# Tile order, bias weighing and expert numbers in the routed stages of a two-layer mixture of experts

**Profile.** One profiled execution on the slowest core, in us unless ns is written; L12 is line 12 of the kernel. 1 busy time (PEld: TensorE's weight loads), 2 busy tenths in 40 slices (PEclk: granted clock), 3 DMA queues, 4 the chain that ended last, 5 costly groups with the idle time before them and its releaser, 6 DMA issues.

```text
span 284.4 us, 8797 instructions
## 1 busy us (share of the span) xinstructions
PE 257.9 (91%) x2323; PEld 215.5 (76%) x2323; DVE 196.7 (69%) x765; ACT 165.1 (58%) x458; POOL 166.5 (59%) x209
## 2 busy tenths in 40 slices
PE   7698969999999999999988579889999999999991
PEld 7573758899899999958434348738898999999880
DVE  3897796889666666516988889847887666666335
ACT  1768475556465665654799786256464656556430
POOL 8667777777454455432635478777777454544600
PEclk9957999999999999999999999999999999999997
DMA  7799933354531101127001102251446511011165
GB/s 228 200 362 357 182 100 93 93 146 117 151 84 40 40 30 39 39 75 251 3 0 37 58 30 87 81 140 61 124 134 153 141 40 40 30 40 37 40 229 225
DMA packets 30582, 31.00 MB, mean 109 GB/s; under 512 B 5060, under 2 KB 23912, under 8 KB 30536
## 3 DMA queue, kind: packets, MB, share of 16 engines
q1 hardware_dynamic: 24928, 20.89, 26.0%
q0 software_dynamic: 4544, 9.38, 10.1%
q10 hardware_dynamic: 1064, 0.16, 0.3%
HBM read 15.90 MB, written 12.42 MB: 100 GB/s over the span
## 4 chain that ended last, share of the span: by engine, by line
PE 59%; POOL 13%; DVE 11%; DMA 7%; issue 5%; ACT 3%; SPq 1%; POOLq 0%; DVEq 0%; ACTq 0%
PE ps L1254 27%; PE ps L1140 10%; PE ps L1142 8%; PE ps L1141 6%; POOL sorted L488 5%; DMA w1raw<-routed 4%; PE ps L1234 3%; DVE bn L743 2%; POOL rstd L459 2%; ACT rows L545 2%; POOL att_r L472 2%; DMA routed<-y,xg 2%; DVE w L808 2%; POOL routed L496 1%; POOL att_r L477 1%
## 5 line engine op out<-in xcount | busy, mean ns | idle before, releaser
L593 ACT ACTIVATE h<-ps,b1T 128x128 f32<-128x128 f32 x312 | 89.2, 368 | 68.3 <-PE ps L1142 65.3
L496 POOL DMA_INDIRECT routed<-y,xg x78 | 74.9, 961 | 57.4 <-DVE y L961 48.8
L1254 PE MATMUL ps<-w,h 128*128 x624 | 89.0, 287 | 0.0
L488 POOL DMA_INDIRECT sorted<-rows,slot x64 | 65.1, 1017 | 25.2 <-issue 19.0
L1254 PEld LDWEIGHTS ps<-w,h 128*128 128x128 f32 x624 | 75.3, 191 | 2.1
L1142 PE MATMUL ps<-xgT,w 128*128 128x128 f16 x312 | 63.8, 223 | 0.0
L1140 PE MATMUL ps<-xgT,w 128*128 128x128 f16 x312 | 62.8, 223 | 0.3
L1141 PE MATMUL ps<-xgT,w 128*128 128x128 f16 x312 | 62.0, 219 | 0.0
L951 DVE CAST xgT<-ps 128x128 f16<-128x128 f32 x78 | 22.5, 288 | 31.0 <-PE ps L1142 25.3
L961 DVE SCALAR_TENSOR_TENSOR y<-ps,xg,y 128x128 f32<-128x128 f32 x78 | 27.4, 351 | 10.8 <-PE ps L1254 6.3
L1140 PEld LDWEIGHTS ps<-xgT,w 128*128 x312 | 30.1, 97 | 6.2 <-issue 2.8
(11 more groups left out here) (163 smaller groups left out, 315.3 us busy)
## 6 DMA issues: line engine op xcount, KB each, us to landing
xg<-sorted SPq DMA_DIRECT2D x78, 65.0 KB
w1raw<-routed SPq DMA_DIRECT2D x8, 512.0 KB, 6.2
w1raw<-in_L_ffn_Wfc SPq DMA_DIRECT2D x1, 2048.0 KB, 12.2
rows<-rows SPq DMA_DIRECT2D x8, 256.0 KB, 5.2
routed<-y,xg POOLq DMA_INDIRECT x78, 2.7
sorted<-pads SPq DMA_DIRECT2D x16, 65.0 KB
xs<-in_L_attn_x SPq DMA_DIRECT2D x4, 256.0 KB, 3.5
sorted<-rows,slot POOLq DMA_INDIRECT x64, 4.4
```

What stands on the lines that cost most here:

```text
L488: pool.indirect_dma_start(out=sorted_dram[layer][:, :], out_offset=bass.IndirectOffsetOnAxis(ap=slot[:, at + t:at + t + 1], axis=0), in_=r ...
L496: pool.indirect_dma_start(out=routed_dram[layer][:, :], out_offset=bass.IndirectOffsetOnAxis(ap=xgt_i[:, i, C:C + 1], axis=0), in_=y[:, i ...
L593: ins = act.activation(h[:, i % H_BUFS, at], bank(i % UP_BANKS)[:, at], ACT.Gelu_apprx_tanh, scale=un_reg, bias=b1T[:, ds(e * J + j, 1)])
L1254: ins = pe.matmul(to, h[:, i % H_BUFS, j * P:(j + 1) * P], w2f[:, ds(e * HID + j * C, C)], start=(j == 0), stop=(j == J - 1))
```

**Old kernel.**

| | us |
|---|---|
| median of 3 runs | 287.42 (285.98 to 288.4) |
| the profiled execution, its own time | 286.23 |
| its span in the trace | 284.4 |
| TensorE matmuls busy | 257.9 (91%) |
| VectorE busy | 196.7 (69%) |
| ScalarE busy | 165.1 (58%) |
| GpSimd busy | 166.5 (59%) |

**Task.**

```
x = x + 0.5 * ffn(layernorm(x))
x = x + att(layernorm(x))          # gated recurrence over time, not touched by the change
x = x + 0.5 * ffn(layernorm(x))

def ffn(x):                        # 2048 rows of 128, 8 experts, 2 chosen per row
    shared = gelu(xf @ Wfc_s + bfc_s) @ Wproj_s + bproj_s
    probs = softmax(xf @ Wr)
    topk_p, topk_i = top_k(probs, 2); topk_p /= sum(topk_p)
    gate = zeros.at[row, topk_i].add(topk_p)
    for e in range(8):
        h = gelu(xf @ Wfc[e] + bfc[e]) @ Wproj[e] + bproj[e]
        routed = routed + h * gate[:, e:e + 1]
    return shared + routed
```

**Modification.** The expert numbers are no longer packed: VectorE writes one word per tile, and TensorE and ScalarE read four words at a time, every four tiles of a stage, three tiles ahead; no shift or mask follows. ScalarE multiplies the tile's bias by the gates behind the gelu of the tile; VectorE only evicts and reads no expert numbers. TensorE's step is turn, down, up. There are three banks for the turned tiles and three buffers of xgT, and two banks for up instead of three; VectorE evicts two tiles behind instead of three.

```diff
-PACK = 8
-WORDS = 4
+READ = 4
-UP_BANKS = 3
+UP_BANKS = 2
-TURN_BANKS = (6, 5)
+TURN_BANKS = (6, 5, 7)
-Y_BANKS = (7, 3, 4)
+Y_BANKS = (2, 3, 4)
...
         def read_experts(eng, regs, layer, i):
-            if i in FIRST[0:STAGES]:
-                s = FIRST.index(i)
-                at = slice(s * WORDS, s * WORDS + -(-SIZE[s] // PACK))
+            if i < G and (i - FIRST[stage(i)]) % READ == 0:
+                s = stage(i)
+                n, at = min(READ, FIRST[s + 1] - i), s * TABLE + i - FIRST[s]
                 eng.wait_ge(experts_known, STAGES * layer + s + 1)
-                eng.load(regs[at], tile_word[0:1, at])
+                eng.load(regs[i:i + n], tile_expert[0:1, at:at + n])
 
         def expert(eng, regs, i):
-            at, bit = word(i)
-            return eng.snap((eng.snap(regs[at], min_val=0, max_val=E ** PACK - 1) >> bit) & (E - 1))
+            return eng.snap(regs[i], min_val=0, max_val=E - 1)
...
+            def weigh_bias(layer, i, e):                      # ScalarE
+                if layer or i >= U:
+                    act.wait_ge(scattered[i % U], 16 * (runs(layer, i) - 1))
+                act.activation(y[:, i % U, :], b2[:, ds(e * C, C)], ACT.Copy, scale=xgt[:, i, C + 1:C + 2]
+                               ).then_inc(bias_ready, 1)
...
                 for i in range(G):
-                    gelu(layer, i, expert(act, regs, i))
+                    e = expert(act, regs, i)
+                    gelu(layer, i, e)
+                    if i == 0 and layer == 0:
+                        act.wait_ge(bias_joined, 1)
+                    weigh_bias(layer, i, e)
                     read_experts(act, regs, layer, i + READ_AHEAD)
...
-                link(dve.scalar_tensor_tensor(tile_expert[:, 0:n], rt[:, 0, 0:n], float(E - 1), power8[:, 0:n], ALU.min,
-                                              ALU.mult))
-                    dve.tensor_reduce(tile_word[:, s * WORDS:s * WORDS + words],
+                dve.tensor_scalar(tile_expert[:, at], rt[:, 0, 0:n], float(E - 1), None, ALU.min).then_inc(experts_known, 1)
...
             def split(layer, i):
                 dve.wait_ge(xg_turned, layer * G + i + 1)
-                if i >= 2:
-                    dve.wait_ge(up_ready, layer * G + i - 1)
...
-            def evict(layer, i, e):
-                if layer or i >= U:
-                    dve.wait_ge(scattered[i % U], 16 * (runs(layer, i) - 1))
+            def evict(layer, i):
                 gate = xgt[:, i, C + 1:C + 2]
-                link(dve.tensor_scalar(y[:, i % U, :], b2[:, ds(e * C, C)], gate, None, ALU.mult))
+                dve.wait_ge(bias_ready, layer * G + i + 1)
                 dve.wait_ge(down_ready, layer * G + i + 1)
...
             def turn(layer, i):
-                else:
-                    pe.wait_ge(xgT_ready, layer * G + i - 1)
...
             def up(layer, i, e):
-                if i + 2 >= G:
-                    pe.wait_ge(xgT_ready, layer * G + i + 1)
+                pe.wait_ge(xgT_ready, layer * G + i + 1)
...
                 for i in range(G + 2):
                     if i + 2 < G:
                         turn(layer, i + 2)
+                    if i >= 2:
+                        down(layer, i - 2, e[i - 2])
                     if i < G:
                         e.append(expert(pe, regs, i))
                         up(layer, i, e[i])
-                    if i >= 2:
-                        down(layer, i - 2, e[i - 2])
                     read_experts(pe, regs, layer, i + READ_AHEAD)
```

More of the change, by code:

```diff
@@ L69 @@
 LAYERS = 2
-assert C == P and E == 8 and SIZE_MAX <= min(TABLE, PACK * WORDS)
+assert C == P and E == 8 and SIZE_MAX <= TABLE and TABLE % READ == 0
 def macaron(nc, x_in, gamma, beta, wg, bg, wc, bc, wfc_s, bfc_s, wproj_s, bproj_s, wr, wfc, bfc, wproj, bproj, out):
@@ L192, in macaron @@
         rt = sb("rt", [P, 2, SIZE_MAX])
-        tile_expert = sb("tile_expert", [P, PACK * WORDS])
-        tile_word = sb("tile_word", [P, STAGES * WORDS], I32)
-        power8 = sb("power8", [P, PACK * WORDS])
+        tile_expert = sb("tile_expert", [P, STAGES * TABLE], I32)
         tile_row = sb("tile_row", [P, STAGES * TABLE], I32)
@@ L204, in macaron @@
         xgt_i = xg[:, 0:G * RW].bitcast(I32).rearrange("p (g w) -> p g w", w=RW)
-        xgT = sb("xgT", [P, 2, 2, P], F16)
+        xgT = sb("xgT", [P, 3, 2, P], F16)
         h = sb("h", [P, H_BUFS, HID])
@@ L277, in macaron @@
         y_ready = sem("y_ready")
+        bias_ready = sem("bias_ready")
+        bias_joined = sem("bias_joined")
         routed_back = [sem(f"routed_back_{g}") for g in range(NB)]
@@ L297, in stage @@
             return next(s for s in range(STAGES) if i < FIRST[s + 1])
-        def word(i):
-            s = stage(i)
-            return s * WORDS + (i - FIRST[s]) // PACK, 3 * ((i - FIRST[s]) % PACK)
         def read_experts(eng, regs, layer, i):
-            if i in FIRST[0:STAGES]:
-                s = FIRST.index(i)
-                at = slice(s * WORDS, s * WORDS + -(-SIZE[s] // PACK))
+            if i < G and (i - FIRST[stage(i)]) % READ == 0:
+                s = stage(i)
+                n, at = min(READ, FIRST[s + 1] - i), s * TABLE + i - FIRST[s]
                 eng.wait_ge(experts_known, STAGES * layer + s + 1)
-                eng.load(regs[at], tile_word[0:1, at])
+                eng.load(regs[i:i + n], tile_expert[0:1, at:at + n])
         def expert(eng, regs, i):
-            at, bit = word(i)
-            return eng.snap((eng.snap(regs[at], min_val=0, max_val=E ** PACK - 1) >> bit) & (E - 1))
+            return eng.snap(regs[i], min_val=0, max_val=E - 1)
         def runs(layer, i):
@@ L449, in _ @@
             pool.iota(pads_i[:, :, C], [[P, PADS]], base=KN, channel_multiplier=1).then_inc(pads_made, 1)
-            pool.memset(tile_expert[:, :], 0.0)
-            for q in range(PACK):
-                pool.memset(power8[:, :].rearrange("p (w q) -> p w q", q=PACK)[:, :, q:q + 1], float(E ** q))
             def ln_rstd(layer, g):
@@ L527, in _ @@
         def _(act):
-            regs = [act.alloc_register(f"act_expert_{k}") for k in range(STAGES * WORDS)]
+            regs = [act.alloc_register(f"act_expert_{k}") for k in range(G)]
             un_reg = act.alloc_register("act_un")
@@ L738, in _ @@
             link = steps.link
-            regs = [dve.alloc_register(f"dve_expert_{k}") for k in range(STAGES * WORDS)]
             def add_stats(g):
@@ L790, in join_biases @@
                 dve.wait_ge(b2_loaded, 32)
-                link(dve.tensor_tensor(b2[:, :].rearrange("p (e c) -> p e c", c=C), b2_loaded_all[:, 0:E],
-                                       b2_loaded_all[:, E].unsqueeze(1).broadcast_to([P, E, C]), ALU.add))
+                dve.tensor_tensor(b2[:, :].rearrange("p (e c) -> p e c", c=C), b2_loaded_all[:, 0:E],
+                                  b2_loaded_all[:, E].unsqueeze(1).broadcast_to([P, E, C]), ALU.add).then_inc(bias_joined, 1)
             def split_shared():
@@ L916, in find_rows @@
                                              ALU.add).then_inc(rows_known, 1)
-                link(dve.scalar_tensor_tensor(tile_expert[:, 0:n], rt[:, 0, 0:n], float(E - 1), power8[:, 0:n], ALU.min,
-                                              ALU.mult))
-                words = -(-n // PACK)
-                with nc.allow_low_precision(reason="whole numbers below 2 ** 24"):
-                    dve.tensor_reduce(tile_word[:, s * WORDS:s * WORDS + words],
-                                      tile_expert[:, 0:words * PACK].rearrange("p (w q) -> p w q", q=PACK), AX.X, ALU.add
-                                      ).then_inc(experts_known, 1)
+                dve.tensor_scalar(tile_expert[:, at], rt[:, 0, 0:n], float(E - 1), None, ALU.min).then_inc(experts_known, 1)
             def take_tiles(s):
@@ L947, in split @@
                 dve.wait_ge(xg_turned, layer * G + i + 1)
-                if i >= 2:
-                    dve.wait_ge(up_ready, layer * G + i - 1)
-                src = bank(TURN_BANKS[i % 2], P)
-                link(dve.tensor_copy(xgT[:, i % 2, 0, :], src))
-                dve.tensor_tensor(xgT[:, i % 2, 1, :], src, xgT[:, i % 2, 0, :], ALU.subtract).then_inc(xgT_ready, 1)
-            def evict(layer, i, e):
-                if layer or i >= U:
-                    dve.wait_ge(scattered[i % U], 16 * (runs(layer, i) - 1))
+                src = bank(TURN_BANKS[i % 3], P)
+                link(dve.tensor_copy(xgT[:, i % 3, 0, :], src))
+                dve.tensor_tensor(xgT[:, i % 3, 1, :], src, xgT[:, i % 3, 0, :], ALU.subtract).then_inc(xgT_ready, 1)
+            def evict(layer, i):
                 gate = xgt[:, i, C + 1:C + 2]
-                link(dve.tensor_scalar(y[:, i % U, :], b2[:, ds(e * C, C)], gate, None, ALU.mult))
+                dve.wait_ge(bias_ready, layer * G + i + 1)
                 dve.wait_ge(down_ready, layer * G + i + 1)
@@ L964, in routed_tiles @@
             def routed_tiles(layer):
```

(29 more changed lines are left out.)

**Outcome.** Run time went down by 5.5%.

| | before | after |
|---|---|---|
| median, us | 287.6 (285.98 to 288.4) | 271.26 (270.27 to 273.59) |
| ratio to before, 95% interval | | 0.945 (0.9375 to 0.9526) |
| profiled execution: own time, span, us | 286.23, 284.4 | 270.27, 268.5 |
| TensorE matmuls busy, us | 257.9 (91%) | 241.7 (90%) |
| VectorE busy, us | 196.7 | 168.2 |

A forecast was written before the change was run, and what follows sets the result against it. The prediction took TensorE to bound the routed stages: 287.4 + 19.2 for reads - 5.5 for the lighter step = 301.1 us, less 2 us for hidden reads, so 299 us, 8 times in 10 between 288 and 306.

The forecast's parts named there:

- TensorE sets the pace: In the routed stages TensorE was taken to bound the time, with most of ScalarE's 68.3 us idle spent waiting for up products.
- ScalarE stayed under the step: ScalarE, at 1.14 us of gelu a tile, gets one more 128x128 operation per tile and stays under TensorE's step.
- What the lighter step is worth: TensorE's routed tiles lose the shift and mask, worth at most 0.07 us each, 5.5 us over 78 tiles.
- the quickest step of before: TensorE's plain tile step of 1.84 us, against a mean of 1.91; the distance capped the saving at 0.07 us per tile.
- TensorE's products stay the same; only their order turns: In TensorE's routed step, the products were expected unchanged and only reordered; no time was counted for this.
- What a read costs: Reading expert numbers into TensorE's registers: 0.28 us per word and 0.11 per read, 19.2 us more over both layers.
- two steps of before: TensorE steps behind a one-word and a three-word read, 2.30 and 2.86 us, taken as 0.39 and 0.95 over 1.91.
- The prediction's rival: Those two steps' excess has another cause and four-word reads hide behind queued matmuls: about 282 us; any faster result got 0.14.
- VectorE isn't the pace: VectorE loses a bias multiplication per tile and the register work; the prediction counted nothing for it.

**Why the prediction was wrong.**

The prediction was 299 us, slower; the kernel took 271.26 us, 5.5% faster. The main cause of the gain is that two operations (the shift and mask, and a multiplication for the address) and a separate wait left TensorE's instruction stream in nearly every routed tile, and only a move came in. That stream, not the matmuls, set the pace before: its operations follow each other mostly at 0.09 to 0.13 us without a long break, in sum 1.83 us per tile before and 1.58 us after, and the measured step fell from 1.93 to 1.68 us. At 1.68 us the products themselves are dense, so a plain step of the changed kernel stands at their floor. When a second wait on the turn and the packed numbers were put back into the changed kernel, it took 290.04 us, although the new order of the steps, the new banks and ScalarE's bias stayed. Each of the two alone cost 9.6 us.

- **TensorE sets the pace: right, but as to which part of it, wrong.** The prediction read ScalarE's waits for the up products and held the products to be the limit. The products have gaps of up to 0.15 us in the second half of an up, with no other engine as the cause; after the change they come 0.06 us apart. ScalarE stayed under the step, as predicted: with the bias it is busy 121.5 us on 78 tiles, 1.56 us a tile, and still waits 29.9 us for the up products.
- **What the lighter step is worth: mis-sized.** The prediction took the quickest step of before, 1.84 us, as the floor of the products and so allowed at most 0.07 us per tile, 5.5 us. But that step was paced by the stream as well; the floor, from the products' own distances, is 1.68 us. By the distances in the stream, the change takes out 74 waits of 0.126, 62 shifts and masks of 0.124, 16 moves of 0.088 and 82 multiplications of 0.093 us, and puts in 78 moves of 0.088 us: 26.05 - 6.86 = 19.2 us.
- **The wait was overlooked.** "TensorE's products stay the same; only their order turns" left out that turn had two waits and now has one. The second was an instruction of its own; put back into the changed kernel, always fulfilled, it made 280.84 us of 271.26.
- **What a read costs: wrong.** The prediction took two steps of before, one behind a read of one word and one behind three, and drew a line through them: 0.28 us per word, 19.2 us for 62 more words and 16 more reads. The line doesn't hold for four. In the traces one word took 0.31 to 0.32 us in the loops, three words 0.77 and 0.85 us, and four words mostly 0.33 us. The 20 reads inside the loops took 7.6 us together, the 4 of before 2.2 us: 5.3 us more, not 19.2. The prediction's rival was that those two steps had another cause and that a read of four hides behind queued products, 282 us. It had the direction, but neither of its conditions held: the next operation came 0.36 us behind the read of one word and 0.83 us behind that of three, and steps with a read took 2.04 us in the changed kernel where plain ones took 1.68. A read of four is cheap, not hidden, and the larger gain lay elsewhere.
- **VectorE isn't the pace: right within 2 us.** With the bias alone moved to ScalarE, the kernel before took 285.21 us, 0.7% faster (0.4% to 1.1%). What exactly that frees wasn't traced.

The sum by these terms, 19.2 - 5.3 + 1.7 for the bias, is 15.6 us; the two routed stages lost 15.4 us, and the kernel 16.3 us. The sum leaves out the floor of the products, which cost little here only because the lighter stream came out level with it. The order of the steps by itself isn't shown to be worth anything: with it and without the lighter stream the kernel was 0.9% slower than before. With the three turn banks that came along, by the code, the wait for the split halves can stand on up's first address operation; no run shows the third bank alone. Moving that wait in the old arrangement, so that up waits for the next tile's halves, made 314.97 us, because the halves weren't ready and the whole stream stood.

**What to carry to other kernels.**

When an engine is "91% busy" and its short instructions come at uneven distances with no engine to blame, list the operations of its sequencer, take the distance from each to the next, and add them up over one step: if the sum comes near the step and lies above the time of the products at their densest, instructions taken out of the stream help until that floor is reached, and a fulfilled wait counts as one. Don't take the quickest step of a kernel as the floor of its work: add up the products at the distances they have where they follow each other without gaps (1.68 us here, where the quickest of the prediction's steps had 1.84). A price per item drawn from two sizes shouldn't be carried to a third size; look up the duration of the instruction itself, which the trace had here.

**What the runs showed of the hardware that was not expected.**

- A semaphore wait that is always fulfilled costs TensorE's stream 0.126 us when it is an instruction of its own, and nothing that shows when it rides on an address operation: address operations with and without a wait have the same distance of 0.124 us.
- Reading registers from a table in on-chip memory isn't priced by the word: over all runs one word took 0.31 to 0.42 us, two 0.53 to 0.73, three 0.77 to 0.85, four mostly 0.33. The Trainium skill (Runtime: NRT & Kernel Launch, Instruction fetch mechanics) gives about 200 ns per register for register loads "even for bulk", and it speaks of loads from HBM. No run here loads registers from HBM; from on-chip memory four in 0.33 us are 83 ns each, so that figure isn't the price of these reads. Why four are as quick as one wasn't tested.
- The same expression for a tile's number gave 78 moves of 0.088 us in the changed kernel and 4 in the kernel before with only the numbers unpacked, whose steps have the other order; whether the order is the reason wasn't tested.
